# Moments of three normalisations inside the attentions, the fourth layer's context in 6 KB rows, one bias product on ScalarE

## The edit

- `take_moments` and `take_rstd` compute mean, variance and reciprocal deviation of one batch right after its update inside the attentions of the first, third and fourth layers. `apply_norm` replaces `normalise` ahead of three feed-forwards: it only scales and transposes, and each transpose waits for its own batch. The tiles of the moments live for the whole kernel.
- The product of the padding mask with the largest float, for the first batch of the third layer alone, is issued by ScalarE in place of GpSimd.
- In the fourth attention values are laid out with twelve consecutive context rows (6 KB) per partition in place of one row in each of twelve chunks; chunk c then holds the keys c, c+12, c+24, ..., and the transposes of the probabilities read every twelfth column. The keys of the next batch are loaded ahead of the values of this one.

```diff
+def take_moments(nc, K, dve, b, done):
+    nc.vector.bn_stats(K["st"][:], K["X"][:, b, :]).then_inc(done, 1)
+    dve.wait_ge(done, 2 * b + 1)
+    nc.vector.bn_aggr(K["mv"][:, b, :], K["st"][:]).then_inc(done, 1)
+def take_rstd(nc, K, pool, b, moments, done):
+    pool.wait_ge(moments, 2 * b + 2)
+    nc.gpsimd.tensor_scalar(K["rs"][:, b:b + 1], K["mv"][:, b, 1:2], EPS, None, ALU.add).then_inc(done, 1)
+    pool.wait_ge(done, 2 * b + 1)
+    nc.gpsimd.tensor_tensor(K["rs"][:, b:b + 1], K["rs"][:, b:b + 1], K["mhalf"][0:T, 0:1], ALU.pow).then_inc(done, 1)
...
-    def scale_pad(self, pool, n):
-
-        pool.wait_ge(self.ld_mask, (n + 1) * 16)
-        self.nc.gpsimd.tensor_scalar(self.bias[n % 2][:], self.pad[:], FLT_MAX, None, ALU.mult).then_inc(self.pad_scaled, 1)
+    def scale_pad(self, eng, n):
+        eng.wait_ge(self.ld_mask, (n + 1) * 16)
+        b = self.bias[n % 2][:]
+        if n == B:
+            i_ = self.nc.scalar.activation(b, self.pad[:], ACT.Identity, scale=FLT_MAX)
+        else:
+            i_ = self.nc.gpsimd.tensor_scalar(b, self.pad[:], FLT_MAX, None, ALU.mult)
+        i_.then_inc(self.pad_scaled, 1)
...
-                            if h_ == 9 and n + 1 >= B:
+                            if h_ == 9 and n + 1 > B:
                                 pool.wait_ge(max_ready, n * H + 9)
                                 self.scale_pad(pool, n + 1)
...
+                        if h_ == 9 and B < n < N:
+                            take_rstd(nc, K, pool, n - 1 - B, moments_done, rstd_done)
+                    take_rstd(nc, K, pool, B - 1, moments_done, rstd_done)
...
+                        if h_ == 9 and n + 1 == B:
+                            act.wait_ge(max_ready, n * H)
+                            self.scale_pad(act, n + 1)
...
+                        if h_ == 8 and B < n < N:
+                            dve.wait_ge(x_done, n)
+                            take_moments(nc, K, dve, n - 1 - B, moments_done)
...
+                    dve.wait_ge(x_done, N)
+                    take_moments(nc, K, dve, B - 1, moments_done)
...
+                        if n and j == 3 and c == 9:
+                            take_rstd(nc, K, pool, n - 1, moments, rstd_done)
+                take_rstd(nc, K, pool, B - 1, moments, rstd_done)
...
+                        if c == 4 and k >= 3 and (k - 3) % G0 == G0 - 1:
+                            dve.wait_ge(dve_out, ring.emptied(0, f"out{k - 3}", "v"))
+                            take_moments(nc, K, dve, (k - 3) // G0, moments)
...
+def apply_norm(nc, K, name, XN, XT, loads=None):
+    X = K["X"]
+    with Scope(nc, name, "right") as s:
+        xt_ps = s.banks("xt", 2)
+        xn_ready, xt_full, xt_done = s.sem("xn_ready"), s.sem("xt_full"), s.sem("xt_done")
+        with nc.Block() as block:
+            @block.sync
+            def _(sp):
+                if loads:
+                    loads.open_loads(sp)
+            @block.vector
+            def _(dve):
+                for b in range(B):
+                    nc.vector.tensor_scalar(XN[:, b, :], X[:, b, :], K["mv"][:, b, 0:1], K["rs"][:, b:b + 1],
+                                            ALU.subtract, ALU.mult).then_inc(xn_ready, 1)
+            @block.tensor
+            def _(pe):
+                for b in range(B):
+                    pe.wait_ge(xn_ready, b + 1)
+                    i_ = nc.tensor.transpose(xt_ps[b // 4][:, (b % 4) * T:(b % 4 + 1) * T], XN[:, b, :],
+                                             K["ident"][0:T, 0:T])
+                    if b % 4 == 3:
+                        i_.then_inc(xt_full, 1)
+            @block.scalar
+            def _(act):
+                for n in range(2):
+                    act.wait_ge(xt_full, n + 1)
+                    nc.scalar.copy(XT[:, 4 * n * T:4 * (n + 1) * T], xt_ps[n][:, 0:4 * T]).then_inc(xt_done, 1)
...
-            normalise(nc, K, "ln0f", XN, XT, side="right", loads=heads)
+            apply_norm(nc, K, "ln0f", XN, XT, heads)
...
+            def keys_of(c):
+                return len(range(c, S2, NC_CTX))
 
...
-                    m = (NC_CTX - 1) * KC
+                    def load_keys(b):
+                        sp.dma_start(kT[b][:], ctxT_dram[b]).then_inc(k_loaded[b], 16)
+                    def load_values(b):
+                        full, ctx = S2 // NC_CTX, self.ins["ctx_1024"][b]
+                        sp.dma_start(V[b][0:full].rearrange("p c d -> p (c d)"),
+                                     ctx[0:full * NC_CTX, :].rearrange("(p c) d -> p (c d)", c=NC_CTX)).then_inc(v_loaded[b], 16)
+                        sp.dma_start(V[b][full:full + 1, 0:S2 % NC_CTX, :].rearrange("p c d -> p (c d)"),
+                                     ctx[full * NC_CTX:S2, :].rearrange("(p c) d -> p (c d)", p=1)).then_inc(v_loaded[b], 16)
+                    load_keys(0)
                     for b in range(B):
-                        sp.dma_start(kT[b][:], ctxT_dram[b]).then_inc(k_loaded[b], 16)
-                        sp.dma_start(V[b][:, 0:NC_CTX - 1, :],
-                                     self.ins["ctx_1024"][b, 0:m, :].rearrange("(c p) d -> p c d", p=KC)).then_inc(v_loaded[b], 16)
-                        sp.dma_start(V[b][0:LAST, NC_CTX - 1, :], self.ins["ctx_1024"][b, m:S2, :]).then_inc(v_loaded[b], 16)
+                        if b + 1 < B:
+                            load_keys(b + 1)
+                        load_values(b)
...
+                    for b in range(B):
+                        take_rstd(nc, K, pool, b, moments, rstd_done)
...
-                            kc, c0 = chunk_rows(c), chunk_at(c)
-                            i_ = nc.tensor.transpose(t_ps[i % 2][0:kc, x * T:(x + 1) * T], prob[n % 2][:, c0:c0 + kc],
+                            kc = keys_of(c)
+                            i_ = nc.tensor.transpose(t_ps[i % 2][0:kc, x * T:(x + 1) * T], prob[n % 2][:, c:S2:NC_CTX],
                                                      ident[0:T, 0:T])
...
-                                kc = chunk_rows(c)
+                                kc = keys_of(c)
...
+                            dve.wait_ge(x_done, n - 1)
+                            take_moments(nc, K, dve, n - 2, moments)
...
-                normalise(nc, K, "ln2f", XN, XT, side="right")
+                apply_norm(nc, K, "ln2f", XN, XT)
...
-        normalise(nc, K, "ln3f", XN, XT)
+        apply_norm(nc, K, "ln3f", XN, XT)
```

More of the change, by code:

```diff
@@ L733, in run @@
             applied = [sem(f"applied{i}") for i in range(2)]
+            moments_done, rstd_done = sem("moments"), sem("rstd_done")
             x_round, h_round, q_order, q2_stored = sem("x_rounded"), sem("h_rounded"), sem("q_order"), sem("q2_stored")
@@ L1316, in attention0 @@
         ln_out, affine, side_ready = sem("ln_applied"), sem("affine"), sem("side_ready")
+        moments, rstd_done = sem("moments"), sem("rstd_done")
         out_of = {"a": act_out, "v": dve_out}
@@ L2626, in flamingo @@
              "lt8": s.sb("lt8", [P, 8, 8]), "tri": s.sb("tri", [T, T]), "ones": s.sb("ones", [T, T]),
-             "mhalf": s.sb("mhalf", [P, 16])}
+             "mhalf": s.sb("mhalf", [P, 16]),
+             "st": s.sb("st", [T, 6]), "mv": s.sb("mv", [T, B, 2]), "rs": s.sb("rs", [T, B])}
         ctxT_dram = nc.dram_tensor("ctxT", [B, P, S2], F32, kind="Internal").ap()
```

## The program it belongs to

```python
def _layernorm(x, axis=-1, eps=1e-05):
    m = jnp.mean(x, axis=axis, keepdims=True)
    v = jnp.var(x, axis=axis, keepdims=True)
    return (x - m) / jnp.sqrt(v + eps)
...
# third layer, 16 heads: the bias of the scores
scores = jnp.einsum('bhtd,bhsd->bhts', q, k) * scale
scores = scores + attn_mask[None, None, :, :]
scores = jnp.where(key_padding_mask[:, None, None, :], -jnp.inf, scores)
...
# fourth layer, one head
kp = jnp.einsum('bsd,ed->bse', k, Wk)
vp = jnp.einsum('bsd,ed->bse', v, Wv) + bv
qp = jnp.einsum('bsd,ed->bse', q, Wq) + bq
probs = jax.nn.softmax(jnp.einsum('bqd,bkd->bqk', qp, kp) * scale, axis=-1)
ctx = jnp.einsum('bqk,bkd->bqd', probs, vp)
return jnp.einsum('bqd,ed->bqe', ctx, Wo) + bo
...
x = x + jnp.tanh(g_xattn[3]) * _L3_xattn_ref(ctx_1024, ctx_1024, _layernorm(x, axis=-1), ...)
x = x + jnp.tanh(g_ffn[3]) * _L3_ffn_ref(_layernorm(x, axis=-1), ...)
```

## Baseline

| | us |
|---|---|
| device time, median of 3 | 2002.59 (2000.39 to 2011.99) |
| profiled execution, device time | 1999.84 |
| profiled execution, span | 1997.8 |
| PE busy in the span | 1818.5 (91%) |
| DVE busy | 1510.0 (76%) |
| ACT busy | 1216.5 (61%) |
| POOL busy | 956.0 (48%) |
| DMA, mean rate | 76 GB/s |

### One profiled run, no edit

How to read it: one execution, slowest core, us unless ns; L and a number is a source line. 1 busy time by engine, 2 the same in 40 slices (tenths; PEclk the granted TensorE clock), 3 DMA queues, 4 the chain that set the end, 5 groups by cost and what they waited for, 6 DMA issues and landing times. The chain is left out here.

```text
span 1997.8 us, 39628 instructions
## 1 busy us (share of the span) xinstructions
PE 1818.5 (91%) x14976; PEld 1288.3 (64%) x14976; DVE 1510.0 (76%) x2912; ACT 1216.5 (61%) x2016; POOL 956.0 (48%) x946
## 2 busy tenths in 40 slices
PE   3799999999999997689999999899999999597858
PEld 3556666666666664368888877677777778454544
DVE  3787887778788874678888899898899878554445
ACT  1466666666666662267777877687878888223212
POOL 1286767668666754157777877633343330000000
PEclk8799999999999998789999999799999999798979
DMA  2300001000000001385555544344444444043622
GB/s 70 93 18 16 16 16 30 16 16 16 16 15 16 0 1 39 109 154 139 133 130 134 133 104 103 105 118 118 118 104 104 100 113 104 1 118 100 153 77 80
DMA packets 86120, 152.03 MB, mean 76 GB/s; under 512 B 26696, under 2 KB 62808, under 8 KB 81196
## 3 DMA queue, kind: packets, MB, share of 16 engines
q1 hardware_dynamic: 81606, 130.49, 26.5%
q10 hardware_dynamic: 4326, 19.02, 3.8%
HBM read 121.58 MB, written 27.91 MB: 75 GB/s over the span
## 5 line engine op out<-in xcount | busy, mean ns | idle before, releaser
L1065 DVE CUSTOM_DVE_ANT_0 attn_prob<-attn_score,heads_bias 100x1444 f32<-100x1444 f32 x256 | 424.3, 1657 | 108.6 <-PE attn_score L859 105.9
L988 ACT ACTIVATE attn_prob<-attn_prob,attn_nmax 100x1444 f32<-100x1444 f32 x256 | 383.9, 1500 | 97.7 <-DVE attn_nmax L1065 89.3
L1377 POOL TENSOR_TENSOR attn_acc<-attn_acc,attn_z 121x400 f32<-121x400 f32 (+2 forms) x352 | 366.6, 1042 | 66.5 <-ACT attn_z L1541 19.3
L869 PEld LDWEIGHTS attn_ring<-k_ident,attn_prob 100*121 100x121 f32 (+1 forms) x3072 | 366.9, 187 | 26.9 <-issue 3.0
L1534 ACT ACTIVATE attn_z<-attn_score,attn_bias 121x400 f32<-121x400 f32 (+2 forms) x416 | 246.4, 593 | 205.2 <-PE attn_score L1415 202.2
L869 PE MATMUL attn_ring<-k_ident,attn_prob 100*121 100x100 f32 (+1 forms) x3072 | 366.8, 269 | 0.7
L1426 PE MATMUL attn_av<-attn_z,attn_V 121*128 121x400 f32 (+2 forms) x832 | 352.3, 508 | 0.0
L1415 PE MATMUL attn_score<-attn_Q,attn_kT 128*121 128x400 f32 (+2 forms) x832 | 348.6, 502 | 3.4 <-DVE attn_rm L1603 3.2
L1603 DVE SCALAR_TENSOR_TENSOR attn_rm<-attn_score,attn_bias,attn_rm 121x400 f32<-121x400 f32 (+2 forms) x384 | 242.1, 630 | 123.6 <-ACT attn_z L1534 120.6
L981 ACT COPY attn_pT<-attn_ring 121x400 f32<-121x400 f32 x428 | 207.3, 490 | 92.0 <-PE attn_ring L869 79.9
L797 POOL TENSOR_TENSOR attn_pT<-attn_pT,heads_GT 121x400 f32<-121x400 f32 x201 | 206.4, 1042 | 116.8 <-ACT attn_pT L981 116.1
(11 more groups left out here) (416 smaller groups left out, 2374.6 us busy)
## 6 DMA issues: line engine op xcount, KB each, us to landing
heads_stack<-keyparts SPq DMA_DIRECT2D x192, 270.8 KB
keyparts<-heads_kparts SPq DMA_DIRECT2D x16, 1083.0 KB, 5.5
ffn_G<-gates SPq DMA_DIRECT2D x64, 200.0 KB, 3.5
heads_keys<-ctxT ACTq DMA_DIRECT2D x14, 722.0 KB, 10.8
ctxT<-attn_ctxT SPq DMA_DIRECT2D x8, 722.0 KB, 3.2
attn_kT<-ctxT SPq DMA_DIRECT2D x8, 722.0 KB, 10.1
L0a_ctx<-in_ctx SPq DMA_DIRECT2D x8, 665.5 KB
attn_V<-in_ctx SPq DMA_DIRECT2D x8, 665.5 KB
```

The costliest lines, as they stand in the source:

```text
L869: i_ = nc.tensor.transpose(ps[0:kc, x * T:(x + 1) * T], prob[:, s % NP, c0:c0 + kc], ident[0:T, 0:T])
L988: nc.scalar.activation(p, p, ACT.Exp, bias=nmax[:, n % 2, h_:h_ + 1], scale=-1.0, accum_out=den[:, n % 2, h_:h_ + 1]).then_inc(prob_ready, 1)
L1065: v.tensor_tensor_reduce(prob[:, s % NP, :], s_ps[0:T, 0:S2], bias[n % 2][:], 1.0, FLT_MAX, ALU.add, ALU.min, nmax[:, n % 2, h_:h_ + 1]).t ...
L1377: nc.gpsimd.tensor_tensor(a[0:kc, :], a[0:kc, :], zz[0:kc, c, :], ALU.add).then_inc(summed, 1)
```

## Measured

Faster: a run takes 1.5% less time than it did.

The changed kernel takes 1971.64 us in the median of four executions (1966.04 to 1977.27), against 2001.49 us before. The ratio is 0.9854 with a 95% interval of 0.9827 to 0.9880, that is 24 to 35 us less.

What follows compares the result with a forecast made beforehand. The prediction took three separate places, each with its own limit, to act and their gains to add: 13 (normalisations) - 3 (hidden moments) + 9 (seam) + 14 (fourth attention) = 33 us saved, so 1970 us, range 1956 to 1986.

Steps and rivals of the forecast that it cites:

- Normalisations: Ahead of the first, third and fourth feed-forwards: moments moved under attentions, transposes following their own batch, save 4.4 us each, 13 us.
- Hidden moments: Moments moved inside the attentions cost VectorE an estimated 3 us, mostly in the third layer's attention, where it is nearly full.
- Seam: Second to third layer: padding product on ScalarE removes TensorE's gap and four slow heads, 12 us, of which 9 us taken.
- Fourth attention: TensorE waits 15.0 us for keys queued behind values in 512-byte pieces; longer pieces and keys ahead save 14 us.
- The rival of the forecast, reads of every twelfth column: Fourth attention: strided reads double transposes (about 13 us), eating the loads' gain; part of the about 2011 us case, slower 0.03.

## Review

### Why the prediction was right

The time, 1971.6 us, lies 2 us from the 1970 us forecast and inside the range of 1956 to 1986 us. Not every step was right: one term was three times too large, one cost did not come, and the cause named for the largest part was wrong though its size was near. The places that the diff touches gave 28 us in the traces, not the 33 forecast; that the medians fell by 30 us, from 2001.5 to 1971.6, is in part luck.

**Main cause of the outcome.** The gain is waiting taken away in three places. In the profiled executions, 24.3 us apart, three normalisations that stood alone between blocks gave 12.6 us, the loads of the fourth attention 12.4 us and the seam of second and third layers 3.0 us; a chance stop took 5.8 us back, and the rest is small. The loads got faster because a transfer of 113 rows per batch, which made all loads behind it late, was gone. With the moments alone the kernel took 1983.8 us (11 to 20 us less), with the fourth attention's part alone 1986.1 us (9 to 16 us less). The product on ScalarE was not run alone: its 3.0 us are read from the traces.

**Normalisations: 13 us forecast, 12.6 us measured.** Statistics of eight batches, reciprocal deviation and the transposes' wait for all batches were serial time. The forecast took 4.4 us off each; the traces give 4.2 us each. Ahead of the first and the fourth feed-forward the time between last update and router fell from 10.3 to 6.1 us.

**Hidden moments: a cost of 3 us forecast, none measured.** The third layer's 128 heads took 415.6 us before and 414.7 us after, 414.3 us with the moments alone, and 414.2 or 414.3 us in five of the seven kernels without them. The first layer's attention took 652.5 us before and 652.3 us after. VectorE is busy in the third layer (359 us of the 405 from 1285 to 1690 us in the kernel before), but TensorE more so (393 us) and sets the pace, and 0.3 us and 0.2 us of work once per batch fit in VectorE's idle time.

**Seam: 9 us forecast, 3.0 us measured. This is the term that was mis-sized.** The forecast took TensorE's whole gap and four slow heads behind it off, 12 us (its own terms, 5.8 us and four times 1.7, add to 12.6), and kept 3 us back. In the trace of before only three heads are slow (transposes of 2.60 us, the fourth has 1.41 again), and the seam is 9.3 us longer than the same heads a batch earlier: more was not there to gain. ScalarE's product took 1.39 us and was no trouble. But TensorE still waited 2.5 us, since VectorE had two scalings of 1.0 and 1.2 us, each ending 0.1 us behind a GpSimd weighting, and the scale factors between them (1.1 us) in front of its next maximum. Behind this wait, too, three heads' transposes took 2.60 us. The gap fell from 5.8 to 2.5 us and the slow heads all stayed. The forecast also set the VectorE scaling of 4.5 us down to the product beside it. When the product was moved one head earlier on GpSimd, clear of the scaling, the scaling took 4.65 us all the same, beside four weightings that GpSimd had to catch up with, and the kernel took 2000.9 us against 1999.3 us.

The Trainium skill, "SBUF — State Buffer", section "SBUF: two separate sides", says that GpSimd and VectorE, when VectorE runs in a mode that takes both ports or has two inputs in SBUF, share one pair of ports as an exclusive lock: whichever starts first has it for its whole instruction, and the other fully blocks. The traces agree in the blocking: the scaling of 0.34 us took 4.65 us and ended 0.1 us after GpSimd's fourth weighting, and before it took 4.53 us and ended 0.1 us after the second weighting behind the product. They differ in how long it lasts: both times the scaling waited through several GpSimd instructions in a row and not through one. Which mode it ran in no row tells.

**Fourth attention: 14 us forecast, 12.4 us measured, with the wrong cause.** The forecast held that keys queue behind values in 512-byte pieces, and that longer pieces and keys ahead cure it. That the keys stood behind values is right; the length of the pieces was not the reason, and the order did not set the rate:

- Keys ahead alone took 7.8 us off the stretch from the first key load to the last update, but the batches' scores still started 9.5 us apart; with the new layout the order added nothing (77.0 us without it, 78.3 us with it).
- 512-byte pieces on 120 partitions, with four of 1444 keys left out of the weighted sum, brought the scores to 7 us apart and the stretch to 72.75 us.
- With the one transfer of 113 rows cut into 112 and 1, and nothing else, the stretch fell from 90.8 to 78.4 us and the time to 1985.2 us, 10 to 23 us less. With the transfer of 121 partitions cut into 120 and 1 instead, the stretch fell to 87.2 us and the time by 1 to 7 us. As the kernel with the moments alone had 87.75 us with the old loads, the traces do not show that the 121 cost anything; the times show a little.
- In the kernel before, fifteen of the sixteen shares of a batch's keys landed within 0.6 to 1.5 us, and the last 1.95 to 2.7 us behind them, in every batch but the first; TensorE started 0.05 us after it (1848.23 and 1848.28 us).

So the loads were slow because one share of them ran late, and the 113-row transfer made it late. In the kernel before, the DMA engines were busy 68% of a window of 40 us in which TensorE waited for them again and again. The change's layout has 120 partitions and a remainder of 2 KB per batch, and cured this in passing.

The Trainium skill, "DMA: Bandwidth & Descriptors", section "Why a DMA increments its semaphore by 16 and not by 1", says that a transfer from SyncE's queue is spread over the largest number of engines up to 16 that divides its slowest dimension on both sides. By that rule 113 rows go to 1 engine, 121 to 11, 112 to 16 and 120 to 15. The updates of the values' semaphore agree in number: before, a batch's values landed in 12 updates, as 11 and 1 make; with 112 rows and 1 row in place of the 113 they landed in 28, as 11, 16 and 1 make; with 120 partitions and the small remainder, as in the change, in 16, as 15 and 1 make. By the rule and these counts all 113 rows went through one engine, and the share that lands last is the one that stands behind them. Which of the engines it was stands in no row here.

**The rival of the forecast, reads of every twelfth column,** came true in part. It feared that the transposes double; they went from 1.67 to 2.47 us per batch, 6.4 us for eight. In the kernel with 120 partitions and neighbouring columns the stretch is 5.6 us shorter than in the changed one, but its chunks are also one column shorter and four keys are left out, so this is not the step's alone. The forecast's sum had no term for it. Most of the cost lies in four of the twelve chunks: with the step, weight loads of 121 columns took 349 ns on average and loads of 120 columns 230.

**Chance.** A stop of TensorE for 2.8 us and the low clock behind it cost the profiled execution 5.8 us. It appeared at the same matmul in a kernel that only issued the product one head earlier on GpSimd and was absent in eight others, so it can come without the change; with one trace of each kernel, whether the change makes it likelier stays open. Another kernel's profiled execution, with only the fourth attention changed, lost some 6 us to a low clock in another batch of the same layer. The stop may be part of the spread of the four times (1966, 1968, 1975, 1977 us; the traced one is the 1975), but the pairs lie 9 us apart and only one of the four has a trace, so this is not shown.

### What to carry to other kernels

When loads set the pace, look at each transfer's row count before its piece length or its order: a remainder with an awkward count (here 113) can slow all that queues behind it, and cutting one row off was as good as a new layout. Serial blocks between pipelined stages gave what was forecast, since small work moved into a stage with another bottleneck cost nothing. A shorter gap need not give back the slow clock behind it: at the seam three heads were slow behind 2.5 us as behind 5.8. Count only the part of the wait that surely ends, and first measure how much longer the place is than the same work elsewhere.

### What the hardware showed that was not expected

- The 113 rows of one 57 KB transfer per batch cost 12.4 us over eight batches against 112 rows and 1 row, more than their bytes can: at the 231 GB/s that the 120-partition kernel reached, 8 x 57 KB are 2 us.
- TensorE's transposes of 100 x 121 elements (with the step, 100 x 120 in eight of twelve) took 2.47 us per twelve with a step of twelve columns (48 bytes) in the operand that is loaded as weights, 1.67 us with neighbouring columns. The moving operand was the same. With the step an odd count cost far more than its one column: 349 ns per weight load of 121 columns, 230 ns of 120. With neighbouring columns it was 185 against 137 ns.
- A VectorE scaling of 0.34 us took 4.53 and 4.65 us beside unbroken GpSimd work, although each of GpSimd's instructions took only about 1 us in the second case.
- TensorE stopped for 2.5 and 2.8 us after the same 14th matmul in two executions of two kernels, waiting for nothing that the profile shows, and ran at its low clock afterwards.
- The clock fell behind a wait of 2.5 us at the seam: in 1259 to 1272 us of the changed kernel the granted clock is 0.52, near the lower of the two levels, 1.2 GHz; in the 9 us before, with TensorE busy for 6.6 of them, it is 1.00.
